# Router of a two-layer transformer kernel made per batch: logits and expert choice in two halves, attention heads normalised two tiles at once, inverse norms from one power on POOL, the last quad's layer norm on VectorE

## What was changed

1. `sim_scale` goes from VectorE; POOL completes sim_n itself: power of -0.5, minimum with 1e12, product with sim.
2. `heads1` handles two tiles with one reciprocal on [128,32] and one product on [128,256]; ot_read counts pairs. The banks of heads, projections and residuals are dealt out anew, and TensorE makes all sixteen head tiles ahead of the first projection.
3. For the third layer norm `stats` adds to the variance both epsilon and 0 in one operation (vv, 8 columns a quad), and POOL's power of -0.5 gives both roots (rs2). `norms` on POOL goes; the inverse norms come from three small operations on VectorE per batch.
4. VectorE normalises the last quad (`last_out`); ScalarE has the other three.
5. Per batch: transpose its two quads, make the logits of its eight tiles (bank 1 or 5), choose its experts in operations on 128 elements. The exponential and the closing four stay whole. ScalarE makes op_hi ahead of the exponential.
6. The constant phalf goes, eps2 comes: one fill on POOL more.

```diff
+        vv, rs2 = sb("vv", [P, NQ, 2, QUAD]), sb("rs2", [P, NQ, 2, QUAD])
+        eps2 = sb("eps2", [P, 2, QUAD])
...
         def heads_at(t):
 
-            n = 4 * (t // 2 % 2) if t < KB else 5 + (t - KB) // 2 % 3
+            n = 4 * (t // 2 % 2) if t < 3 * QUAD else 6 + t // 2 % 2
             return bank(n)[:, t % 2 * 2 * P:(t % 2 + 1) * 2 * P]
 
-        logits_at = bank(1)
+        def logits_at(b):
+
+            return bank(1 + 4 * b)[:, 0:KB * E]
...
-            fill(phalf[:], 0.5)
+            fill(eps2[:, 0], EPS)
+            fill(eps2[:, 1], 0.0)
...
                 pool.wait_ge(ln_var[n], q + 1)
-                pool.tensor_tensor(rstd[:, q, :], ve[:, q, :], half[:, 0:QUAD], ALU.pow).then_inc(ln_std[n], 1)
+                if n == 2:
+                    pool.tensor_tensor(rs2[:, q].rearrange("p s t -> p (s t)"), vv[:, q].rearrange("p s t -> p (s t)"),
+                                       half[:, 0:2 * QUAD], ALU.pow).then_inc(ln_std[n], 1)
+                else:
+                    pool.tensor_tensor(rstd[:, q, :], ve[:, q, :], half[:, 0:QUAD], ALU.pow).then_inc(ln_std[n], 1)
...
             pool.wait_ge(sim_root, 1)
-            pool.tensor_tensor(sim_n[:], sim_n[:], phalf[:, 0:E], ALU.pow).then_inc(sim_root_done, 1)
+            pool.tensor_tensor(sim_n[:], sim_n[:], half[:, 0:E], ALU.pow).then_inc(sim_step, 1)
+            pool.wait_ge(sim_step, 1)
+            pool.tensor_scalar(sim_n[:], sim_n[:], 1e12, None, ALU.min).then_inc(sim_step, 1)
+            pool.wait_ge(sim_step, 2)
+            pool.tensor_tensor(sim_n[:], sim_sb[:], sim_n[:], ALU.mult).then_inc(sim_ready, 1)
             second_parts(0, NWE)
...
-                tiles = slice(b * KB, (b + 1) * KB)
-                pool.tensor_tensor(r1[0][:, tiles], r1[0][:, tiles], phalf[:, tiles], ALU.pow).then_inc(nrm_root, 1)
-
-            for b in range(NB):
-                root(2, 2 * b)
-                root(2, 2 * b + 1)
-                norms(b)
+            for q in range(NQ):
+                root(2, q)
...
             def heads_tile(t):
-                if QUAD <= t < KB:
-                    pe.wait_ge(ot_read, t // 2 * 2 - QUAD + 2)
-                elif t >= KB + 6:
-                    pe.wait_ge(ot_read, t // 2 * 2 - 4)
+                if QUAD <= t < 3 * QUAD:
+                    pe.wait_ge(ot_read, t // 2 - 1)
...
             def project_T(q):
 
-                pe.wait_ge(ot_read, max(4 * q + 4, (6, 8, 12, 16)[q]))
+                pe.wait_ge(ot_read, (2, 4, 6, 8)[q])
...
             def project(q):
 
+                if q == 2:
+                    pe.wait_ge(ot_read, 7)
                 add_rows(res_bank(2, q), xa[:, tiles(q), :])
...
             def x3_T(q):
 
-                pe.wait_ge(ln_out[2], q + 1)
+                if q < NQ - 1:
+                    pe.wait_ge(ln_out[2], q + 1)
+                else:
+                    pe.wait_ge(last_out, 1)
                 tiles_T(xb, q, x3_bank(q)).then_inc(x3T_ps, 1)
...
-                if s >= NS - 2:
-                    for t in range((s - NS + 2) * QUAD, (s - NS + 3) * QUAD):
+                    for t in range(QUAD):
                         heads_tile(t)
+            for t in range(QUAD, 2 * QUAD):
+                heads_tile(t)
             seg_out(NS - 1)
 
             project_T(0)
             project_T(1)
+            for t in range(2 * QUAD, 3 * QUAD):
+                heads_tile(t)
             pe.wait_ge(seg_o_free, NS)
-            for t in range(KB, KB + 6):
+            for t in range(3 * QUAD, NT):
                 heads_tile(t)
             project(0)
             project(1)
-            for t in range(KB + 6, NT):
-                heads_tile(t)
             project_T(2)
+            project(2)
             project_T(3)
-            project(2)
             project(3)
-            for q in range(NQ):
-                x3_T(q)
             pe.wait_ge(sim_ready, 1)
-            for t in range(NT):
-                if t % KB == 0:
-                    pe.wait_ge(x3T_sb, 2 * (t // KB) + 2)
-                mm = pe.matmul(logits_at[:, t * E:(t + 1) * E], xT[:, t * P:(t + 1) * P], sim_n[:], start=True, stop=True)
-            mm.then_inc(lg_ps, 1)
+            for b in range(NB):
+                for q in range(2 * b, 2 * b + 2):
+                    x3_T(q)
+                for t in range(KB):
+                    if t < 2:
+                        pe.wait_ge(x3T_sb, 2 * b + t + 1)
+                    n = b * KB + t
+                    mm = pe.matmul(logits_at(b)[:, t * E:(t + 1) * E], xT[:, n * P:(n + 1) * P], sim_n[:],
+                                   start=True, stop=True)
+                mm.then_inc(lg_ps, 1)
...
             normalise(2, 0, xb)
-            for q in range(1, NQ):
-                normalise(2, q, xb)
-                x3_copy(q - 1)
-            x3_copy(NQ - 1)
-            act.wait_ge(ex_in, 1)
-            act.activation(rt[1][:], rt[1][:], ACT.Exp).then_inc(ex_out, 1)
-
+            normalise(2, 1, xb)
+            x3_copy(0)
+            x3_copy(1)
+            normalise(2, 2, xb)
+            x3_copy(2)
+            x3_copy(3)
             act.wait_ge(x3T_sb, NQ)
             for a in range(2):
                 for u in range(2):
                     copy(op_hi[:, a, u, :], xT[:, (2 * a + u) * P:(2 * a + u + 1) * P]).then_inc(op_hi_set, 1)
+            act.wait_ge(ex_in, NB)
+            act.activation(rt[1][:], rt[1][:], ACT.Exp).then_inc(ex_out, 1)
...
-                dve.tensor_scalar(ve[:, q, :], mv[:, q, :, 1], EPS, None, ALU.add).then_inc(ln_var[n], 1)
+                if n == 2:
+                    dve.tensor_tensor(vv[:, q], mv[:, q, :, 1].unsqueeze(1).broadcast_to([P, 2, QUAD]), eps2[:],
+                                      ALU.add).then_inc(ln_var[n], 1)
+                else:
+                    dve.tensor_scalar(ve[:, q, :], mv[:, q, :, 1], EPS, None, ALU.add).then_inc(ln_var[n], 1)
...
-            def sim_scale():
-                dve.wait_ge(sim_root_done, 1)
-                link(dve.tensor_scalar(sim_n[:], sim_n[:], 1e-12, None, ALU.max))
-                link(dve.reciprocal(sim_n[:], sim_n[:]))
-                link(dve.tensor_tensor(sim_n[:], sim_sb[:], sim_n[:], ALU.mult))
-                dve.sem_inc(sim_ready, 1)
-
...
             def heads1(t):
 
-                dve.wait_ge(ot_ps, t // 2 * 2 + 2)
-                o = heads_at(t).rearrange("p (h c) -> p h c", h=H)
-                r = rec[:, t % 2, :]
+                dve.wait_ge(ot_ps, t + 2)
+                o = psum_pair(t).rearrange("p (h c) -> p h c", c=H)
+                r = rec0[:, t // 2 % 2].rearrange("p h r -> p (h r)")[:, 0:2 * H]
                 link(dve.reciprocal(r, o[:, :, DH]))
-                a = xT[:, t * D:(t + 1) * D]
-                dve.tensor_tensor(a.rearrange("p (h d) -> p h d", h=H), o[:, :, 0:DH],
-                                  r.unsqueeze(2).broadcast_to([P, H, DH]), ALU.mult).then_inc(ot_read, 1)
+                a = xT[:, t * D:(t + 2) * D]
+                dve.tensor_tensor(a.rearrange("p (h d) -> p h d", d=DH), o[:, :, 0:DH],
+                                  r.unsqueeze(2).broadcast_to([P, 2 * H, DH]), ALU.mult).then_inc(ot_read, 1)
...
-                if s == 3:
-                    sim_scale()
-                if s >= NS - 2:
-                    for t in range((s - NS + 2) * QUAD, (s - NS + 3) * QUAD):
+                if s == NS - 2:
+                    for t in range(0, QUAD, 2):
                         heads1(t)
+            for t in range(QUAD, 2 * QUAD, 2):
+                heads1(t)
             seg_o(NS - 1)
-            for t in range(KB, KB + 4):
+            for t in range(2 * QUAD, NT, 2):
                 heads1(t)
             stats(2, 0, wo_ps[1])
-            for t in range(KB + 4, NT):
-                heads1(t)
             stats(2, 1, wo_ps[1])
             shift(2, 0)
...
             stats(2, 3, wo_ps[1])
             shift(2, 2)
             shift(2, 3)
-
-            dve.wait_ge(nrm_root, 2)
-            link(dve.tensor_scalar(r1[0][:], r1[0][:], 1e-12, None, ALU.max))
-            link(dve.reciprocal(r1[0][:], r1[0][:]))
...
+            dve.wait_ge(ln_nb[2], NQ)
+            for t in range(QUAD):
+                ins = dve.tensor_scalar(xb[:, tile(3, t), :], res_bank(2, 3)[:, t * D:(t + 1) * D],
+                                        rs2[:, 3, 0, t:t + 1], nb[:, 3, t:t + 1], ALU.mult, ALU.add)
+            ins.then_inc(last_out, 1)
+
+            r_n, r_top, top, r_a = (r[:] for r in r1)
+            r_b = r_sum[:]
+
+            def inverse_norms(b):
+
+                quads = slice(2 * b, 2 * b + 2)
+                n = r_n[:, b * KB:(b + 1) * KB].rearrange("p (t q) -> p q t", q=2)
+                link(dve.scalar_tensor_tensor(out=n, in0=rs2[:, quads, 1, :], scalar=float(D) ** -0.5,
+                                              in1=vv[:, quads, 0, :], op0=ALU.mult, op1=ALU.mult))
+                link(dve.tensor_tensor(n, n, rs2[:, quads, 0, :], ALU.mult))
```

(19 more changed lines are left out.)

83 lines of the change are left out of this document (32 added, 51 removed).

## What the kernel has to compute

```python
x = layernorm(x + segment_attention(x) @ W_out)       # third layer norm
xn = x / max(norm(x, axis=-1), 1e-12)
sn = sim / max(norm(sim, axis=0), 1e-12)               # sim: [128, 16]
logits = xn @ sn - sigmoid(gates)                      # [2048, 16]
gated = relu(logits)
mask = (gated > 0), or the two largest logits where no gated value is above 0
w = softmax(where(mask > 0, gated, -inf))              # router's weights
q, k, v = sum over e of w[:, e] * (x @ proj[e])        # then attention and output projection
```

## The kernel as it stood

| | |
|---|---|
| median of 3 runs | 792.09 us (787.68 to 793.01) |
| the profiled execution: its own time | 790.18 us |
| its span, first to last instruction | 788.3 us |
| mean granted clock of TensorE | 0.936 of full |
| busy: TensorE, weight load, VectorE, ScalarE, POOL | 668.7, 427.5, 629.4, 439.2, 147.5 us |
| share of the span | 85%, 54%, 80%, 56%, 19% |

### Profiler output for the unedited kernel

The page is one execution under the profiler, slowest core; times in us unless marked ns, Lnnn a source line. Parts: engine busy times, 40 slices in busy tenths (PEclk is TensorE's granted clock), DMA queues, the critical chain, the costliest instruction groups (busy, mean ns, idle before and its releaser), DMA issues.

```text
span 788.3 us, 16594 instructions
## 1 busy us (share of the span) xinstructions
PE 668.7 (85%) x5866; PEld 427.5 (54%) x5866; DVE 629.4 (80%) x1128; ACT 439.2 (56%) x953; POOL 147.5 (19%) x285
## 2 busy tenths in 40 slices
PE   7578888888888888899774787699999998998883
PEld 4223333333333333335552565599999997996652
DVE  1699999999999999965544676589999995554996
ACT  3159999999999999985432355111111114554442
POOL 5401000000000000001210156131111122123553
PEclk9669999999999999999976789599999999999998
DMA  6721111111111110004664000000000000000000
GB/s 180 226 44 33 33 32 33 32 33 32 33 32 33 32 32 3 2 3 117 124 175 108 17 6 1 1 1 1 0 1 0 0 0 1 0 0 1 15 15 27
DMA packets 28937, 28.72 MB, mean 36 GB/s; under 512 B 4952, under 2 KB 24920, under 8 KB 28152
## 3 DMA queue, kind: packets, MB, share of 16 engines
q1 hardware_dynamic: 27640, 26.99, 13.7%
q0 software_dynamic: 960, 0.79, 0.4%
q10 hardware_dynamic: 272, 0.07, 0.0%
HBM read 17.74 MB, written 4.98 MB: 29 GB/s over the span
## 4 chain that ended last, share of the span: by engine, by line
PE 54%; ACT 19%; issue 11%; DVE 10%; DMA 3%; POOL 2%; SPq 1%; ACTq 0%; DVEq 0%; POOLq 0%
ACT probs L1303 16%; PE ps_hi L803 13%; PE ps_lo L1134 7%; PE ps_lo L1136 6%; PE ps_lo L1135 6%; PE ps_hi L817 4%; PE ps_hi L1194 2%; DVE probs L1950 2%; DVE mx L1700 1%; PE ps_hi L1185 1%; DVE mx L1617 1%; ACT mrow L1258 1%; PE ps_lo L965 1%; PE ps_lo L1125 1%; PE ps_lo L1176 1%
## 5 line engine op out<-in xcount | busy, mean ns | idle before, releaser
L1617 DVE TENSOR_REDUCE mx<-ps_lo 128x2 f32<-128x1024 f32 x256 | 306.2, 1224 | 7.4 <-PE ps_lo L780 4.1
L1303 ACT ACTIVATE probs<-ps_hi 128x512 f32<-128x512 f32 x512 | 277.9, 597 | 41.4 <-PE ps_hi L803 28.4
L817 PE MATMUL ps_hi<-probs,v_blk 128*32 128x256 f32 x2048 | 164.3, 392 | 6.0 <-ACT mrow L1258 5.8
L803 PE MATMUL ps_hi<-q,k 28*128 28x512 f32 x512 | 129.3, 498 | 29.6 <-ACT probs L1303 14.6
L780 PE MATMUL ps_lo<-k,q 26*128 26x512 f32 x512 | 132.5, 514 | 6.0 <-DVE mx L1617 4.2
L1884 DVE SCALAR_TENSOR_TENSOR tok_cur<-ps_lo,w_cur,tok_cur 128x384 f32<-128x384 f32 x240 | 128.1, 608 | 6.9 <-PE ps_lo L1136 5.6
L803 PEld LDWEIGHTS ps_hi<-q,k 28*128 28x128 f32 x512 | 48.5, 183 | 139.1 <-ACT probs L1303 115.8
L1134 PE MATMUL ps_lo<-w_hi,op_hi 128*128 128x384 f32 (+1 forms) x304 | 108.6, 357 | 17.6 <-DVE probs L1950 10.0
L1135 PE MATMUL ps_lo<-w_lo,op_hi 128*128 128x384 f32 (+1 forms) x304 | 105.9, 348 | 0.0
L1136 PE MATMUL ps_lo<-w_hi,op_lo 128*128 128x384 f32 (+1 forms) x304 | 105.9, 348 | 0.0
L817 PEld LDWEIGHTS ps_hi<-probs,v_blk 128*32 128x32 f32 x2048 | 42.0, 108 | 70.8 <-ACT probs L1303 59.4
(11 more groups left out here) (259 smaller groups left out, 807.6 us busy)
## 6 DMA issues: line engine op xcount, KB each, us to landing
q<-q_parts SPq DMA_DIRECT2D x30, 192.0 KB
k<-k_parts SPq DMA_DIRECT2D x32, 96.0 KB
q_rep<-qk_p SPq DMA_DIRECT2D x24, 128.0 KB, 2.4
q_parts<-qk_hi SPq DMA_DIRECT2D x8, 256.0 KB, 5.3
k_rep<-qk_p SPq DMA_DIRECT2D x24, 64.0 KB, 2.1
xa<-in_L_attn_x SPq DMA_DIRECT2D x4, 256.0 KB, 3.7
q_parts<-qk_lo SPq DMA_DIRECT2D x4, 256.0 KB, 6.1
q<-mrow SPq DMA_DIRECT2D x64, 4.0 KB
```

The lines of the kernel that those rows point to most:

```text
L803: mm = pe.matmul(bank(4 + (2 * n + a) % 3), k0[rows, k_at:k_at + P], q0[rows, h * QN:(h + 1) * QN], start=True, stop=True)
L817: mm = pe.matmul(o_bank()[32 * r:32 * r + 32, 0:OW], v_all[:, at:at + 32], probs0[:, n % P_RING, r * OW:(r + 1) * OW], start=(kb == 0), st ...
L1303: act.activation(probs0[:, n % P_RING, a * QN:(a + 1) * QN], bank(4 + (2 * n + a) % 3), ACT.Exp).then_inc(s0_free, 1)
L1617: dve.reduce_max(mx2[:, j % 2, :, i, kh], bank(2 * (m % 2), 2).rearrange("p (a n) -> p a n", a=2), AX_X).then_inc(max0_done, 1)
```

## Forecast, written ahead of the run

No engine alone bounds it (TensorE 85%, VectorE 80% busy); the relay stage from 454 to 512 us, ending with w_rt, moves the rest. Gains 4.1 + 4.9 = 9.0 us take the median from 792.1 to 783.1, given as 783; range 777 to 789.5.

## Measured

Change in run time: -0.93%.

The changed kernel takes 784.0 us in the median of 14 runs (780.91 to 794.12), the kernel before 791.97 (14 runs): a ratio of 0.9907 with a 95% interval of 0.9883 to 0.9930. That ratio leaves out the executions that fell in a second, slower state of the chip, so it is not quite the quotient of the two medians (0.9899). The profiled execution took 782.26 us, its span 780.4.

A forecast was written before the change was run, and what follows sets the result against it.

The forecast's parts named there:

- A: Rows of maxima: sim_scale leaves VectorE's chain for POOL; gain 4.1 us, bounds 2.7 and 5.1.
- B to F: Tail from heads to complete w_rt: gain 4.9 us, bounds 3.4 and 6.
- B: Heads two tiles at once: quad 1's statistics at 480.7 instead of 482.37, gain 1.7 us, not passed on in full.
- C: POOL's wider powers in the tail: 0.68 us more, four times; only 0.5 us of gain left at the last shift.
- D: ScalarE's normalisations and copies ahead of batch 0's logits, which were to be there at 490.1 to 491.8 us.
- E: Last quad's normalisation on VectorE: four operations, 1.4 us, from 489.2 to 490.65, straight in the router's path.
- F: Router in halves: 5.75 us each, 2.8 more than the whole's 8.7; w_rt complete at 505.5 instead of 510.44.
- The stretch from the last shift to w_rt: Sign of being right: VectorE runs from the last quad's shift to w_rt without a wait, some 16.4 us.
- G: Experts' start: TensorE idles 4.5 us instead of 3.51, both restarts at the lower clock, so nothing charged.
- slower rival: Experts' start: the clock does not come back; up to 11.2 us more over a whole pair, median 794.3; chance 0.06.
- an expert phase longer than 276 us: Sign of being wrong: the program behind complete w_rt takes longer than its present 276 us.
- port rival: Tail: the SBUF port blocks VectorE beside POOL every time; 0.8 us in all, median 783.9; chance 0.07.

The follow-up runs named there:

- sim_only: The kernel before with only the move of sim_scale from VectorE to POOL; 789.72 us, 0.9954 of before.
- all_together: Changed kernel with filled TensorE idle places (last fill 44), last quad on ScalarE, quad 2's statistics ahead of quad 1's shift, four-column powers; 782.95 us, 0.9839 of before.
- sim_back: Changed kernel with the three operations completing sim_n put back on VectorE; 788.35 us, 0.9960 of before.
- sim_quiet: Changed kernel with sim_n completed on VectorE and POOL starting w_lo only afterwards; 784.55 us.
- narrow_power: Changed kernel with POOL's powers on four columns a quad and the norms' powers behind all four; one execution, w_rt complete 0.70 us earlier.
- heads_single: Changed kernel with each pair of head tiles divided into single-tile reciprocals and products; one execution, w_rt complete 1.10 us later.
- last_on_act: Changed kernel with the last quad's normalisation on ScalarE again; 781.51 us, 0.9859 of before.
- whole_router: Changed kernel with all logits behind all four transpositions and the choice in one piece on 256 elements; 787.92 us, 0.9960 of before.
- keep_busy: Changed kernel with unread transpositions in TensorE's idle stretches of the tail, including 20 behind the logits and 36 behind the early products; 781.08 us, 0.9870 of before.
- quiet_filled: Changed kernel with sim_n on VectorE, POOL's w_lo waiting, and eight unread transpositions in TensorE's gap; that round of maxima took 5.18 us.

## Afterwards

### Why the prediction was right

The forecast was 783 us within 777 to 789.5; the median is 784.0. R5 to W went from 56.35 to 47.35, 9.0 us, as forecast. That the total is exact is luck: A gave 0.36 us more than forecast and B to F 0.36 less. The median fell by about 8 us and not by 9, which fits the 0.87 lost behind P.

*A, 4.1 forecast, 4.46 measured.* I took 4.65 and 4.35 for the rounds; both take 4.35. The clock stayed at 1.00 as assumed. That assumption is worth about 1 us and does not hold in every execution: sim_only gained 3.74, and in all_together the two rounds took 10.10, which would be a gain of 3.06. sim_back and sim_quiet show the meeting with w_lo as the cause of the long product.

*B and C, "only 0.5 are left here": 0.77 measured* (R7 to the last shift, 22.33 to 21.56). That POOL would be late next is shown by the waits at three of the shifts and by narrow_power. The first statistics stayed where they were (11.74 to 11.63 us behind R7), but the pairs are what keeps them there: heads_single moved them by 1.24 us.

*D.* The logits of batch 0 came at 486.28, 0.4 us ahead of VectorE, those of batch 1 at 491.92, 1.9 ahead: no wait, as said, although the clock fell to 0.51 in them.

*E.* I put the four operations on the path and let it stand; last_on_act shows that they bring nothing there (W 0.29 earlier without them).

*F, 4.9 for B to F, 4.54 measured.* A half was to cost 5.75; choose(1), which met nothing, took 6.20. I had counted sixteen operations on 128 elements; there are seventeen (0.33), and the stall of 0.18 behind the first I had left out. choose(0) had no such stall and took 6.57: three of its operations took 0.46, 0.43 and 0.52 instead of 0.29 beside POOL's op_lo, 0.54 us for which 0.25 stood in the sum. Of the 4.54, whole_router puts 2.58 on the halves and heads_single 1.10 on the pairs; E takes 0.29 back. The rest of 1.15 (statistics merged, norms gone from POOL, the new order of projections) wasn't taken apart. The stretch from the last shift to w_rt, forecast as 16.4 us, took 17.09. The working also has a slip: from 497.95 a half of 5.75 ends at 503.70 and not at 503.85, so by its own terms the gain was 5.1.

*G, "I charge nothing": 0.87 measured.* This step failed: the lower clock at the restart does not cost the same before and after. Behind P 18 matmuls ran at the lower clock instead of 13, and 5 x 0.145 = 0.7 of the 0.87. It is the slower rival's mechanism, with 0.87 us where the rival had up to 11.2; keep_busy takes it away. The longer idle time (4.49 us, as forecast) is not shown to be the reason: behind idle times of 4.49 to 4.90 us the table has anything from 10 to 19 low matmuls, and sim_quiet, with the same code behind R7 and 4.90 us, has 14 and is only 0.3 us above before. Why the clock comes back sooner in one execution than in another stays open. My own list named an expert phase longer than 276 us as a sign against me, and it is longer.

The port rival fell for the power: shift of quad 0 ran at 477.93 in 0.16 us while POOL's powers ran from 476.23 to 479.62, and the addition with epsilon at 477.74 took 0.17 there. It holds for w_lo (1.98 instead of 0.17) and in part for op_lo (0.43 to 0.52 instead of 0.29). The Trainium skill ("SBUF — State Buffer", section "Who interferes with whom") says that whoever comes second "fully blocks"; the runs agree for the wide subtraction and not for the power, where the measurement decides.

### What to carry to other kernels

Look at what a small operation of one engine runs beside: three operations of 0.6 us in all cost 4.5 us here, of which 2.6 came from meeting another engine's long instruction; some 1 us more came with the lower clock behind TensorE's gap. Splitting a relay stage in two pays even where the halves cost 50% more work, as long as the engine was waiting. Where executions scatter by 1 to 2%, compare distances between marks in traces. Look at the spread of such a distance over variants that should not change it before you believe a single one, and give the clock at the next stage's restart a term of its own.

### What the runs showed of the hardware

- A gap of TensorE of 1.17 us amid short matmuls was followed by the lower clock level (0.50 in 461 to 463 us, sim_quiet); with eight transpositions in it the clock stayed at 1.00 (quiet_filled). It also fell to 0.50 at the same place with no idle time over 0.6 us just ahead (all_together, sim_only).
- With 20 transpositions behind the logits and 36 behind the early products the clock was back at 1.00 ahead of P, and an idle time of 1.02 us ahead of P didn't take it away (keep_busy). It fell to 0.50 in the logits all the same, in 5 us of which TensorE was busy 4.76.
- Behind idle times of 4.5 to 4.9 us ahead of P between 10 and 19 matmuls ran at the lower level; the length of the idle time alone doesn't set the number.
- POOL's power doesn't stop VectorE's operations on two SBUF tensors; its subtractions do: on 128x1024 wholly, on 128x128 by 0.14 to 0.23 us each. The wide one also held up VectorE's maximum of one SBUF tensor (0.68 us instead of 0.17, sim_back and sim_quiet).
- When the clock falls and comes back in the first attention differs from one execution of a kernel to the next. R5 stood at 454.32 and at 460.27; 1.7 of these 6 us had arisen before 36 us.
